# Logits of two chunks at once in the edge loop of a graph layer

**Trace summary.** The page is one execution under the profiler, slowest core; times in us unless marked ns, Lnnn a source line. Parts: engine busy times, 40 slices in busy tenths (PEclk is TensorE's granted clock), DMA queues, the critical chain, the costliest instruction groups (busy, mean ns, idle before and its releaser), DMA issues. The chain is left out here.

```text
span 3140.8 us, 20206 instructions
## 1 busy us (share of the span) xinstructions
PE 1315.2 (42%) x4490; PEld 882.8 (28%) x4490; DVE 1738.5 (55%) x3221; ACT 1293.1 (41%) x2716; POOL 2153.7 (69%) x2142
## 2 busy tenths in 40 slices
PE   2657711222222222221433666666666666661023
PEld 1533400111111111110431444444444444440013
DVE  6878899988888888883944222221122222111147
ACT  1522357777776776772421222222222222221112
POOL 0565657777777777776677777777777777777660
PEclk8878855555555555555556888888888888885557
DMA  4512646766666666656613222222222222221176
GB/s 128 189 54 75 191 134 226 234 210 218 211 225 210 210 215 225 220 189 191 177 38 105 42 42 42 37 32 42 42 42 42 42 42 39 42 42 30 17 257 242
DMA packets 227656, 392.12 MB, mean 125 GB/s; under 512 B 53315, under 2 KB 184050, under 8 KB 220112
## 3 DMA queue, kind: packets, MB, share of 16 engines
q1 hardware_dynamic: 137556, 258.07, 24.0%
q0 software_dynamic: 80880, 124.27, 17.9%
q10 hardware_dynamic: 9100, 8.50, 0.8%
HBM read 201.15 MB, written 189.55 MB: 124 GB/s over the span
## 5 line engine op out<-in xcount | busy, mean ns | idle before, releaser
L1217 POOL DMA_INDIRECT stage_got<-ffn_rows,setup_src_ffn x1024 | 988.4, 965 | 327.3 <-issue 327.3
L1217 POOL DMA_INDIRECT edges_got<-gnn_rows,edges_src_gnn x728 | 751.6, 1032 | 240.5 <-issue 221.5
L2115 PE MATMUL stage_ph<-ffn_xt_all,stage_w 128*128 128x448 f32 x896 | 408.9, 599 | 466.9 <-ACT stage_hid L2169 202.5
L1324 DVE TENSOR_TENSOR_SCAN stage_y<-stage_decays,stage_y 128x960 f32<-128x960 f32 (+2 forms) x288 | 527.2, 1879 | 10.5 <-issue 10.4
L1340 ACT ACTIVATE stage_rows<-stage_y 128x320 f32<-128x320 f32 (+1 forms) x120 | 443.7, 3698 | 0.0
L1233 DVE TENSOR_TENSOR stage_chunk_parts<-stage_got,edges_ffn_ed_edge 128x64 f32<-128x64 f32 x64 | 18.1, 282 | 716.3 <-DMA stage_got<-ffn_rows,setup_src_ffn 716.3
L2115 PEld LDWEIGHTS stage_ph<-ffn_xt_all,stage_w 128*128 128x128 f32 x896 | 183.0, 208 | 614.3 <-ACT stage_start_parts L2169 202.3
L1613 PE MATMUL stage_pm<-setup_ident,stage_mix_parts 128*128 128x128 f32 x98 | 33.1, 441 | 668.6 <-DVE stage_mix_parts L1686 391.6
L1282 ACT ACTIVATE stage_y<-stage_chunk_parts 128x64 f32<-128x64 f32 (+1 forms) x120 | 30.3, 253 | 601.6 <-DVE stage_chunk_parts L1254 600.5
L1300 DVE TENSOR_TENSOR stage_y<-edges_got,stage_y 128x896 f32<-128x896 f32 x168 | 266.6, 1694 | 0.3 <-ACT stage_y L1282 0.3
L1613 PEld LDWEIGHTS stage_pm<-setup_ident,stage_mix_parts 128*128 128x128 f32 x98 | 14.2, 203 | 699.2 <-DVE stage_mix_parts L1686 622.6
(11 more groups left out here) (465 smaller groups left out, 2711.0 us busy)
## 6 DMA issues: line engine op xcount, KB each, us to landing
state_gnn<-stage_rows SPq DMA_DIRECT2D x56, 1848.0 KB, 7.3
y<-search_found SPq DMA_DIRECT2D x28, 896.0 KB, 4.4
tail_fin_y<-y SPq DMA_DIRECT2D x7, 3584.0 KB, 18.1
stage_got<-ffn_rows,setup_src_ffn POOLq DMA_INDIRECT x1024, 2.4
edges_got<-gnn_rows,edges_src_gnn POOLq DMA_INDIRECT x784, 3.7
state_ffn<-stage_rows SPq DMA_DIRECT2D x64, 192.0 KB, 1.8
mix_rows<-stage_mix_parts SPq DMA_DIRECT2D x49, 131.0 KB, 2.2
x_again_mix<-mix_rows SPq DMA_DIRECT2D x7, 917.0 KB, 6.2
```

The source lines that it names most:

```text
L1217: pool.indirect_dma_start(out=got[:, u, t, :], out_offset=None, in_=self.row_dram[g.name][:, :], in_offset=bass.IndirectOffsetOnAxis(ap=sr ...
L1324: ins = dve.tensor_tensor_scan(some, r[s][:, 0:b - a, :].rearrange("p c t -> p (c t)"), some, 0.0, ALU.mult, ALU.add)
L2115: mm = pe.matmul(ph[:, n % 4, 0:HALF], w1[:, e, k, f * P:(f + 1) * P], xt_all[:, k, at(b * (B * P) + half * HALF, HALF)], start=(k == 0), ...
```

**Starting point.**

- median of 3 runs: 3141.88 us (3141.87 to 3143.28)
- profiled execution: 3142.56 us, span 3140.8 us
- VectorE busy: 1738.5 us, 55%
- ScalarE busy: 1293.1 us, 41%
- GpSimd busy: 2153.7 us, 69%
- TensorE matmul busy: 1315.2 us, 42%
- gathers of the GNN loop, L1217: 728 of 1032 ns, 751.6 us
- stores of the GNN's rows: 56, 1848 KB each, 7.3 us to landing

**Reference program.**

```python
# N = 6250 nodes, E = 100000 edges sorted by dst, H = 4 heads, 64 values per head
e = e_src[:, src] + e_dst[:, dst]
e = where(e > 0, e, 0.01 * e)
def per_head(e_h, z_h):
    m = segment_max(e_h, dst, N)
    ex = exp(e_h - m[dst])
    den = segment_sum(ex, dst, N)
    alpha = ex / maximum(den[dst], 1e-16)
    return segment_sum(alpha[:, None] * z_h[src], dst, N)
...
x = x + gnn(xn, src, dst, ...) + mix(xn, ...)
x = x + ffn(layernorm(x), ...)
```

**Patch.** For the GNN, U = 2: the buffers of logits, maxima, steps and shifts hold L = 2T = 28 edges per head; every even step of VectorE computes them for its own chunk and the next, after waiting for both chunks' gathers, and the odd step computes none. ScalarE copies the steps of a pair with one operation, in even steps. The maxima are kept in two buffers of two chunks instead of four of one. Exponentials, weighing, scans, rows and gathers stay one chunk at a time. For the FFN U = 1.

```diff
+        U = 2 if g is GNN else 1
+        L = U * T
         (e, m, steps, dl, pm) = self.several(
             stack, "chunk_parts",
-            [P, H, T + 1],
-            [P, SLOTS, H, T + 1],
-            [P, 2, H, T + 1],
-            [P, H, T + 1],
-            [P, H, T])
+            [P, H, L + 1],
+            [P, 2, H, L + 1],
+            [P, 2, H, L + 1],
+            [P, H, U * (T + 1)],
+            [P, H, L])
+        by_chunk = dl[:, :, :].rearrange("p h (u t) -> p h u t", u=U)
...
             def logits_sum(dve, c, i, u):
-                dve.wait_ge(gathered[u], i * (16 * T) + 16 * T)
-                dve.tensor_tensor(e[:, :, 1:T + 1], got[:, u, :, C:C + H]..., ed[:, :, at(c * T, T)], ALU.add)
-                dve.tensor_copy(e[:, :, 0:1], m[:, (u - 1) % SLOTS, :, T:T + 1])
+                for k in range(U):
+                    dve.wait_ge(gathered[u + k], i * (16 * T) + 16 * T)
+                dve.tensor_tensor(e[:, :, 1:L + 1], got[:, u:u + U, :, C:C + H]..., ed[:, :, at(c * T, L)], ALU.add)
+                dve.tensor_copy(e[:, :, 0:1], m[:, 1 - c // U % 2, :, L:L + 1])
...
-                if not below(c, SLOTS):
-                    dve.wait_ge(m_taken, c - (SLOTS - 1))
-                dve.wait_ge(steps_ready, c + 1)
-                dve.tensor_tensor_scan(flat(m[:, u, :, :]), flat(steps[:, s, :, :]), flat(e[:, :, :]), 0.0, ALU.add, ALU.max)
+                n = c // U
+                if n >= 2:
+                    dve.wait_ge(m_taken, U * (n - 1))
+                dve.wait_ge(steps_ready, n + 1)
+                dve.tensor_tensor_scan(flat(m[:, n % 2, :, :]), flat(steps[:, n % 2, :, :]), flat(e[:, :, :]), 0.0, ALU.add, ALU.max)
...
             def act_exps(act, c, u):
-                s = u % 2
-                act.wait_ge(logits_ready, c + 1)
+                s, n, k = u % 2, c // U, c % U
+                mine = by_chunk[:, :, k, :]
+                act.wait_ge(logits_ready, n + 1)
...
-                Steps.act_steps(act, c + 1, 1 - s)
+                if k == 0 and (n + 1) * L < W:
+                    Steps.act_steps(act, n + 1)
...
                 def step(c, b, u, i):
                     s = u % 2
-                    edge.logits_sum(dve, c, b, u)
+                    leads = s == 0
+                    if leads:
+                        edge.logits_sum(dve, c, b, u)
                     if has(c, LAG + 1):
                         q_sum(c - LAG - 1, s)
                     dve.drain()
-                    edge.logits_leaky(dve)
+                    if leads:
+                        edge.logits_leaky(dve)
...
-                    edge.logits_out(dve, c, u)
+                    if leads:
+                        edge.logits_out(dve, c)
                     if not first(c):
                         edge.dve_scan(dve, c - 1, 1 - s)
                     edge.dve_weigh(dve, c, u)
```

More of the change, by code:

```diff
@@ L1222, in dve_start @@
                 dve.memset(steps[:, :, :, 0:1], NEG)
-                dve.memset(m[:, SLOTS - 1, :, T:T + 1], NEG)
-                dve.memset(dl[:, :, 0:1], NEG)
+                dve.memset(m[:, 1, :, L:L + 1], NEG)
+                dve.memset(by_chunk[:, :, :, 0:1], NEG)
                 dve.memset(y[:, 0, :, 0:1], 0.0)
@@ L1231, in logits_sum @@
             def logits_sum(dve, c, i, u):
-                dve.wait_ge(gathered[u], i * (16 * T) + 16 * T)
-                dve.tensor_tensor(e[:, :, 1:T + 1], got[:, u, :, C:C + H].rearrange("p t h -> p h t"), ed[:, :, at(c * T, T)], ALU.add)
-                dve.tensor_copy(e[:, :, 0:1], m[:, (u - 1) % SLOTS, :, T:T + 1])
+                for k in range(U):
+                    dve.wait_ge(gathered[u + k], i * (16 * T) + 16 * T)
+                dve.tensor_tensor(e[:, :, 1:L + 1], got[:, u:u + U, :, C:C + H].rearrange("p u t h -> p h (u t)"), ed[:, :, at(c * T, L)], ALU.add)
@@ L1236, in logits_leaky @@
+                dve.tensor_copy(e[:, :, 0:1], m[:, 1 - c // U % 2, :, L:L + 1])
             def logits_leaky(dve):
-                dve.scalar_tensor_tensor(e[:, :, 1:T + 1], e[:, :, 1:T + 1], g.slope, e[:, :, 1:T + 1], ALU.mult, ALU.max)
-            def logits_max(dve, c, u):
-                s = u % 2
-                if not below(c, SLOTS):
-                    dve.wait_ge(m_taken, c - (SLOTS - 1))
-                dve.wait_ge(steps_ready, c + 1)
-                dve.tensor_tensor_scan(flat(m[:, u, :, :]), flat(steps[:, s, :, :]), flat(e[:, :, :]), 0.0, ALU.add, ALU.max)
@@ L1246, in logits_shift @@
-            def logits_shift(dve, c, u):
-                s = u % 2
-                if not first(c):
-                    dve.wait_ge(r_ready, c)
[L1250 to L1254, removed]
+                dve.scalar_tensor_tensor(e[:, :, 1:L + 1], e[:, :, 1:L + 1], g.slope, e[:, :, 1:L + 1], ALU.mult, ALU.max)
@@ new lines, in logits_max, with logits_shift @@
+            def logits_max(dve, c):
+                n = c // U
[3 more added lines that the diff above has]
+                dve.tensor_tensor_scan(flat(m[:, n % 2, :, :]), flat(steps[:, n % 2, :, :]), flat(e[:, :, :]), 0.0, ALU.add, ALU.max)
+            def logits_shift(dve, c):
+                n = c // U
+                if n > 0:
+                    dve.wait_ge(r_ready, c)
+                dve.tensor_tensor(pm[:, :, :], e[:, :, 1:L + 1], m[:, n % 2, :, 1:L + 1], ALU.subtract)
+                dve.tensor_tensor(by_chunk[:, :, :, 1:T + 1], m[:, n % 2, :, 0:L].rearrange("p h (u t) -> p h u t", u=U),
+                                  steps[:, n % 2, :, 1:L + 1].rearrange("p h (u t) -> p h u t", u=U), ALU.add)
@@ L1255, in logits_out @@
+            def logits_out(dve, c):
+                n = c // U
+                dve.tensor_tensor(by_chunk[:, :, :, 1:T + 1], by_chunk[:, :, :, 1:T + 1],
+                                  m[:, n % 2, :, 1:L + 1].rearrange("p h (u t) -> p h u t", u=U), ALU.subtract) \
                    .then_inc(logits_ready, 1)
@@ L1261, in dve_logits, with act_steps @@
                 dve.drain()
-                Steps.logits_max(dve, c, u)
+                Steps.logits_max(dve, c)
                 dve.drain()
-                Steps.logits_shift(dve, c, u)
+                Steps.logits_shift(dve, c)
                 dve.drain()
-                Steps.logits_out(dve, c, u)
-            def act_steps(act, c, s):
-                act.activation(steps[:, s, :, 1:T + 1], neg[:, at(c * T, T)].unsqueeze(1).to_broadcast([P, H, T]), ACT.Copy) \
+                Steps.logits_out(dve, c)
+            def act_steps(act, n):
+                act.activation(steps[:, n % 2, :, 1:L + 1], neg[:, at(n * L, L)].unsqueeze(1).to_broadcast([P, H, L]), ACT.Copy) \
                    .then_inc(steps_ready, 1)
@@ L1274, in act_first @@
                 act.wait_ge(neg_clear, 1)
-                Steps.act_steps(act, 0, 0)
+                Steps.act_steps(act, 0)
             def act_exps(act, c, u):
-                s = u % 2
-                act.wait_ge(logits_ready, c + 1)
+                s, n, k = u % 2, c // U, c % U
+                mine = by_chunk[:, :, k, :]
+                act.wait_ge(logits_ready, n + 1)
                 if not below(c, 2):
                     act.wait_ge(rows_ready, c - 1)
-                act.activation(y[:, s, C:C + H, 1:T + 1], pm[:, :, :], ACT.Exp).then_inc(w_ready, 1)
-                act.activation(r[s][:, 0:RC, :].rearrange("p (h k) t -> p h k t", k=KQ), dl[:, :, :].unsqueeze(2).to_broadcast([P, H, KQ, T + 1]), ACT.Exp)
-                act.activation(r[s][:, RC:RC + H, :], dl[:, :, :], ACT.Exp).then_inc(r_ready, 1)
-                Steps.act_steps(act, c + 1, 1 - s)
+                act.activation(y[:, s, C:C + H, 1:T + 1], pm[:, :, k * T:(k + 1) * T], ACT.Exp).then_inc(w_ready, 1)
+                act.activation(r[s][:, 0:RC, :].rearrange("p (h k) t -> p h k t", k=KQ), mine.unsqueeze(2).to_broadcast([P, H, KQ, T + 1]), ACT.Exp)
+                act.activation(r[s][:, RC:RC + H, :], mine, ACT.Exp).then_inc(r_ready, 1)
+                if k == 0 and (n + 1) * L < W:
+                    Steps.act_steps(act, n + 1)
             def dve_weigh(dve, c, u):
@@ L1332, in act_carry, with act_rows @@
                 act.activation(y[:, s, :, 0:1], y[:, 1 - s, :, T:T + 1], ACT.Copy).then_inc(carried, 1)
-            def act_rows(act, c, i, s, u):
+            def act_rows(act, c, i, s):
                 act.wait_ge(scanned, c + 1)
@@ L1337, in act_rows @@
                     act.wait_ge(stored[s], i * 16)
-                act.activation(rows[:, s, :, C + H:S].rearrange("p t h -> p h t"), m[:, u, :, 1:T + 1], ACT.Copy) \
+                act.activation(rows[:, s, :, C + H:S].rearrange("p t h -> p h t"), m[:, c // U % 2, :, c % U * T + 1:c % U * T + T + 1], ACT.Copy) \
                    .then_inc(m_taken, 1)
@@ L1351, in dve_end @@
                 dve.tensor_copy(fin[:, 0:C + H], y[:, 1, 0:C + H, T])
-                dve.tensor_copy(finm[:, :], m[:, SLOTS - 1, :, T])
+                dve.tensor_copy(finm[:, :], m[:, 1, :, L])
         return Steps
```

(12 more changed lines are left out.)

**Estimate beforehand.** The prediction took GpSimd's gathers to bound the loop, so VectorE's savings gain nothing there; a tail longer by 16.2 us, less 1 us for the gathers, gave +15 and 3157 us, range 3152 to 3161.

**After the run.** The kernel now needs 0.99% more time.

The kernel after takes 3172.5 us (3167.5 to 3174.4, 6 runs) against 3141.9 us: ratio 1.0099, interval 1.0086 to 1.0112, so 27 to 35 us slower. That is twice the loss forecast. The profiled execution of after has a span of 3177.0 us, 36.2 us above that of before; it took 3178.7 us, more than any of the timed ones.

What follows compares the result with a forecast made beforehand.

Steps and rivals of the forecast that it cites:

- Bound by the gathers: In the GNN loop, GpSimd's gathers set the pace, 18.7 us per chunk; VectorE's saved 0.6 to 0.9 us only lengthens its wait.
- The tail of +16 us: At the loop's end, chunk 54 waits for chunk 55's rows: 19.3 us from landing to scan 54 instead of 3.1, +16.2.
- The gathers end where they end now, less about 1 us: At the loop's end, gathers finish about 1 us earlier, as weighing chunk 54 no longer slows three or four of them.

**Why the prediction was half right.**

The prediction was 3157 us, range 3152 to 3161; measured were 3172.5.

**Bound by the gathers: right.** It was said that GpSimd's gathers set the pace and that a lighter VectorE would only wait longer. VectorE's wait for rows rose from 48.9 to 63.2 us in 400 us, and GpSimd never waited for a free slot of gathered rows in that stretch.

**The tail of +16 us: right.** It was said that the chain from the last rows' landing lengthens by a scan, a weighing and small operations. It went from 25.95 to 41.88 us, +15.9, and nothing hid it: GpSimd's idle time ahead of the next stage grew from 9.05 to 22.30 us. With the last 12 chunks computed one at a time it was 26.7 us again and the time 12 us nearer to that of before; with the pair's wait alone put into the kernel before, it was 42.4 us and the kernel 20 us slower. Two smaller terms were not seen and nearly cancel: the last rows landed 2.8 us later behind their gather, and the stage's last stretch was 3.7 us shorter.

**"The gathers end where they end now, less about 1 us": wrong, and this is the step that failed.** They ended 21.6 us later. The gathers' mean of 1.032 us was taken as a constant of GpSimd, though the prediction itself counted on a weighing to slow "three or four" gathers. A gather alone takes 0.95 us, and nearly all that is above that is time in which VectorE's weighing holds it up. How long depends on where in the 1.25 us beat of the gathers (0.95 us and 0.30 us of issue) the weighing starts: 0.8 to 0.9 us in all at best and 2.0 at worst, one case of 2.3 apart. VectorE waits for a gather's landing and then starts its weighing a nearly fixed time behind: 11.45 us in the kernel before, and 11.9 and 27.4 us for the two chunks of a pair in the kernel after. The chain of the kernel before happened to put most weighings at the good point (a mean loss of 1.16 us a weighing past 640 us in the trace), which was luck and not design; the change, by a wider logits chain in even steps and none in odd ones, moved nearly all off it (1.66 us). With that the gathers' busy time went from 751.6 to 773.3 us.

That the weighing does this, and not traffic or the wider operations, is shown by both kernels with a weighing that read its second factor from PSUM and left the weights out: the gathers took 0.946 and 0.950 us on average, the kernel before fell to 3077.1 us and the kernel after to 3092.7, so 15.6 us remained between them, about the tail (16.2 us longer in their profiles). That the starting point does it is shown by the kernel after with 0.6 us of extra VectorE work in every odd step: there the first held gather started 1.18 us into the weighing and not 0.52, the loss at these weighings fell from 1.5 to 0.83 us, gathers were busy 760.5 us instead of 773.3, and the kernel stood 24 us above before and not 31. The pair's wait alone, put into the kernel before, lengthened the gathers by only 3.7 us; by difference, most of the 21.7 us came with the logits' work moving to the even steps.

So the main cause of the loss is in two parts of like size: some 16 us for the longer tail, as the last two chunks now wait for the last rows, and the rest for gathers that are held up longer, 21.7 us in the profiled execution. The timed difference of 30.7 us is less than the profiled one of 36.2, since that execution was itself the longest of the kernel after. How much of the 21.7 us is in its other executions isn't shown.

The Trainium skill has a rule that fits the second part, in "SBUF — State Buffer", section "SBUF: two separate sides": the port pair that VectorE and GpSimd share is an exclusive lock, which whichever starts first holds for the whole instruction, also a VectorE operation with two inputs in SBUF against a GpSimd operation that reads SBUF. For GpSimd's side the traces agree: the held gather ends 2.37 us after the weighing's start, about 0.7 us behind its first operation of 1.69 us, a gather beside one VectorE operation of 6.82 us took 6.94 us, and the weighing holds none once one of its inputs is in PSUM. The other side they don't show: a gather that began 0.11 us ahead of the weighing still took 0.95 us, and the weighing's operations, 1694 ns in the kernel before, took 1692 with the input in PSUM, so VectorE isn't seen to wait for a gather.

**What to carry to other kernels.**

When an engine that sets the pace is slowed by another one's operations, its mean duration is no constant: split it into what it takes alone and what it takes while the other runs, and ask what a change of timing does to their meeting, even where the other engine has slack. Batching two steps of a consumer behind a gather costs one step of the consumer at the end of the loop, since the first of the pair can no longer be worked on while the second is being fetched. Where such a hold-up is found, taking the operand that causes it out of SBUF was worth 63 us in this kernel, far more than the small operations that were merged. (That was measured with the weights left out; whether the weights themselves can stand in PSUM at no other cost wasn't tried.)

**What the hardware showed that was not expected.**

- A wait for VectorE stands in the profile inside the gather's busy time (0.95 us becomes 1.2 to 2.3, once 2.8, and 6.9 beside one long operation), and not as idle time with a releaser; the page's idle column said "issue" throughout.
- The loss goes in steps: one gather gets through per operation of VectorE, whatever the gather's start. 0.6 us more work on VectorE in odd steps made the gathers 12.8 us shorter in sum.
- The scans, 8.4 us a chunk with one input in PSUM, never lengthened a gather; the 0.43 us operation with two inputs in SBUF did, by 0.2 us.
- From the copy of the last state to the next stage it was 18.1 to 18.4 us in the kernels whose last chunks went one at a time, and 14.2 to 14.7 us in those with pairs. In before and after the stretch from the last store's issue to the stage's start was 11.6 and 7.9 us. In the first group GpSimd still issued other gathers (for the FFN) when the last store was issued, in before until 1435.1 us against 1432.6; in the second group these had ended 14 to 17 us before it. Whether they slow the store isn't shown.
